# Local attention of a four-stage kernel: residual through TensorE, exponentials in PSUM, a moved normalisation

## The chip, the cores and the metric

One core of one Trainium2 chip runs the whole program. The metric is the device time of one execution in microseconds; lower is better. All arithmetic that matters here is in fp32.

## The reference, cut to what matters

The input x has 16 sequences of 64 tokens with 512 channels, seen as 1024 rows of 512. Four sublayers follow one another, each of the form `x = x + tanh(gate) * sublayer(layernorm(x))`: windowed attention over context, a routed LoRA layer, rotary attention, a quantised gated MLP. Only the first one is touched. Cut to its core it is:

```python
q = pointwise(Wq, bq, layernorm(x))        # B, C, T
k = pointwise(Wk, bk, ctx); v = pointwise(Wv, bv, ctx)
dots = einsum('bhdt,bhdtw->bhtw', qh, k_win) * hd ** -0.5   # 16 shifted windows of the 512 positions
attn = softmax(dots, axis=-1)
out = einsum('bhtw,bhdtw->bhdt', attn, v_win)
x = x + tanh(g_xattn[0]) * (pointwise(Wo, bo, out))
```

The channels mixed by Wq, Wk, Wv and Wo are the 64 tokens of a sequence; the positions over which the 16-wide window slides are the 512 columns. So a tile is 128 rows (two sequences) by 512 columns.

## The kernel before, in words

`windowed_attention` handles eight tiles, one in each step s of a loop that is written out by hand for every engine; the others wait through semaphores. The engines of a step work on different tiles: in step s the scores of tile s are computed, the softmax and the weighted values of tile i = s-1, and the output of tile s-2. In the first two steps and the last two some of this is absent.

Every engine executes its own instructions strictly in the order written. What matters here:

- **VectorE**: row maxima of the 16 scores (L511), scores minus maximum (L514, out of the PSUM tile T2 into the SBUF tile `att`), the first of three parts of the products of q and k for tile s (L307), sums of the exponentials out of `att` (L520), reciprocal (L521), the normalised weights (L522, in `att`), the second part of the products, `add_output` of tile s-2 (L498: the projected output in PSUM bank M, times the gate, plus x with its bias; then the sums for the next sublayer's layernorm, L678), the third part of the products, `statistics` of tile s+2 (L475 to L477), sixteen products of a spread window and the values (L540), and `normalise` of tile s+2 (L483).
- **ScalarE**: exponentials (L445, in place in `att`), copies of keys and values of tile s+1 out of PSUM (L395, L400), the high fp32r parts of the weights (L421), the turned-back weights (L428), the scores out of PSUM (L435), the queries (L408, L409) and `biased` (L415: x plus the gated output bias).
- **GpSimd**: the fourth part of the products (L307), the low parts of the weights (L347), the reciprocal root for layernorm (L341), and pairwise sums of the sixteen products (L372).
- **TensorE**: `output` of tile s-2 (L593: eight fp32 products with Wo, accumulated in M), keys and values of tile s+1 (L559), turning back the first half of the weights (L613), half of the head sums (L581), turning back the second half, then the sixteen spread windows (L629), among which the other head sums, the queries of tile s+1 (L566) and the turned scores of tile s (L603) are placed. Each spread window after the first three waits until VectorE has used an earlier one.

An fp32 product with 512 columns is two MATMUL instructions in the trace; the eight of `output` show as x16. After the last tile VectorE finishes the statistics of all rows, and every engine waits for the next sublayer to begin.

Of the kernel before, what the change touches and what calls it, by code (L numbers as in the profile page):

```python
# [25 lines left out]
P = 128  # L26
# [192 lines left out]
def windowed_attention(nc, a, g):  # L219
# [3 lines left out]
    with ExitStack() as ctx:  # L223
        def sb(name, shape, dt=F32):
            return ctx.enter_context(nc.sbuf_tensor(name, shape, dt))

        def sem(name):
            return ctx.enter_context(nc.semaphore(name))
# [2 lines left out]
        w4 = sb("w4", [P, 4, P])  # L231
        bias = sb("bias", [P, 4])
        gbo = sb("gbo", [P, 1])
        graw = sb("graw", [P, 4])
        sel = sb("sel", [P, 2, 32])
        spread_f = sb("spread_f", [P, GW, P])
# [26 lines left out]
        var_ready = sem("var_ready")  # L263
        rstd_ready = sem("rstd_ready")
        xn_ready = sem("xn_ready")
        xb_ready = sem("xb_ready")
        q_done = sem("q_done")
        q_ready = sem("q_ready")
        kv_done = sem("kv_done")
# [106 lines left out]
        @block.scalar  # L376
        def _(act):
            act.dma_start(bias[:, :], a["bias"]).then_inc(small_landed, 16)
            act.dma_start(graw[:, :], a["gates"].partition_broadcast(P)).then_inc(small_landed, 16)
            act.dma_start(sel[:, :, :], a["sel"].rearrange("p (a b) -> p a b", a=2)).then_inc(tables_landed, 16)  # L380
            act.dma_start(ident[:, :], a["ident"]).then_inc(tables_landed, 16)
            act.dma_start(spread_f[:, :, :], a["spread"].rearrange("p (w c) -> p w c", w=GW)).then_inc(tables_landed, 16)
            act.wait_ge(small_landed, 32)
            act.activation(gate[:, :], graw[:, :], ACT.Tanh).then_inc(gate_ready, 1)
            act.wait_ge(gate_ready, 1)
            act.activation(gbo[:, :], bias[:, 3:4], ACT.Copy, scale=gate[:, 0:1]).then_inc(gate_ready, 1)
            act.wait_ge(pad_zeroed, 2)

            def keys_values(i):

                act.wait_ge(kv_done, 2 * i + 1)
                if i >= 2:
                    act.wait_ge(prod_ready, PART_LAST * (i - 1))
                    act.wait_ge(last_prod_ready, i - 1)
                act.activation(kpad[:, i % 2, PAD_L:PAD_L + D], RING[0], ACT.Identity, bias=bias[:, 1:2])\  # L395
                   .then_inc(kv_ready, 1)
                act.wait_ge(kv_done, 2 * i + 2)
                if i >= 3:
                    act.wait_ge(r_ready, WIN * (i - 2))
                act.activation(vpad[:, i % 3, PAD_L:PAD_L + D], RING[1], ACT.Identity, bias=bias[:, 2:3])\  # L400
                   .then_inc(kv_ready, 1)

            def queries(i):

                act.wait_ge(q_done, i + 1)
                if i >= 1:
                    act.wait_ge(last_prod_ready, i)
                act.activation(q[:, :], QB, ACT.Identity, bias=bias[:, 0:1]).then_inc(q_ready, 1)  # L408
                act.activation(QB, QB, ACT.Identity, bias=bias[:, 0:1]).then_inc(q_ready, 1)  # L409

            def biased(i):

                act.wait_ge(xn_ready, i + 1)
                act.wait_ge(gate_ready, 2)
                act.activation(x[:, i, :], x[:, i, :], ACT.Identity, bias=gbo[:, 0:1]).then_inc(xb_ready, 1)  # L415

            def high_half(i, h):

                if i >= 1:
                    act.wait_ge(back_done, 2 * (i - 1) + h + 1)  # L420
                act.activation(stack[:, :, 2 * h:2 * h + 2, 0, :], half_windows(h), ACT.Copy).then_inc(hi_ready, 1)  # L421

            def turned_half(i, h):

                act.wait_ge(back_done, 2 * i + h + 1)
                if i >= 1:
                    act.wait_ge(spread_done, WIN * (i - 1) + HALFW * (h + 1))
                act.activation(turned[:, 2 * h:2 * h + 2, :], T2, ACT.Copy).then_inc(turned_ready, 1)  # L428

            def scores_out(i, grp):  # L430

                act.wait_ge(prod_used, 2 * i + grp + 1)
                if i >= 1 and grp == 0:
                    act.wait_ge(fwd_done, i)
                act.activation(sc[:, grp, :], S, ACT.Copy).then_inc(sc_ready, 1)  # L435

            keys_values(0)
            queries(0)
            act.wait_ge(tables_landed, 48)
            act.activation(spread[:, :, :], spread_f[:, :, :], ACT.Copy).then_inc(spread_ready, 1)  # L440
            for s in range(NT + 1):
                i = s - 1
                if s >= 1:
                    act.wait_ge(shifted, s)
                    act.activation(att[:, :, :, :], att[:, :, :, :], ACT.Exp, scale=float(LHD) ** -0.5)\  # L445
                       .then_inc(exp_ready, 1)
                if s + 1 < NT:
                    keys_values(s + 1)
                if s >= 1:
                    act.wait_ge(att_ready, s)  # L450
                    high_half(i, 0)
                    high_half(i, 1)
                    turned_half(i, 0)
                    turned_half(i, 1)
                if s < NT:
                    scores_out(s, 0)
                    scores_out(s, 1)
                    if s + 1 < NT:
                        queries(s + 1)
                    biased(s)  # L460


        @block.vector
        def _(dve):
# [26 lines left out]
                    dve.wait_ge(prod_used, 2 * (i - 1) + part // 2 + 1)  # L491
                products(dve, QB, i, part).then_inc(prod_ready, 1)

            def add_output(i):

                dve.wait_ge(out_done, i + 1)
                dve.wait_ge(xb_ready, i + 1)
                dve.scalar_tensor_tensor(x[:, i, :], M, gate[:, 0:1], x[:, i, :], ALU.mult, ALU.add).then_inc(x_ready, 1)  # L498
                dve.wait_ge(x_ready, i + 1)
                row_sums(dve, g, st, i)  # L500

# [4 lines left out]
            for s in range(NT + 2):  # L506
                i = s - 1
                if 1 <= s <= NT:

                    dve.wait_ge(fwd_done, s)  # L510
                    link(dve.tensor_reduce(mx[:, :, :], T_win.rearrange("p b w h -> p b h w"), AX.X, ALU.max))  # L511
                    if s >= 2:
                        dve.wait_ge(lo_ready, 2 * i)
                    dve.tensor_tensor(att[:, :, :, :], T_win, mx[:, :, :].unsqueeze(2).broadcast_to([P, D // P, WIN, BH]),  # L514
                                      ALU.subtract).then_inc(shifted, 1)
                if s < NT:
                    part_of_products(s, 0)
                if 1 <= s <= NT:
                    dve.wait_ge(exp_ready, s)
                    link(dve.tensor_reduce(sm[:, :, :], att[:, :, :, :].rearrange("p b w h -> p b h w"), AX.X, ALU.add))  # L520
                    link(dve.reciprocal(rs[:, :, :], sm[:, :, :]))  # L521
                    dve.tensor_tensor(att[:, :, :, :], att[:, :, :, :],  # L522
                                      rs[:, :, :].unsqueeze(2).broadcast_to([P, D // P, WIN, BH]), ALU.mult)\
                       .then_inc(att_ready, 1)
                if s < NT:
                    part_of_products(s, 1)
                if s >= 2:
                    add_output(s - 2)
                if s < NT:
                    part_of_products(s, 2)  # L530
                if s + 2 < NT:
                    statistics(s + 2)
                if 1 <= s <= NT:
                    for n, w in enumerate(ORDER):
                        if i >= 1 and n % 4 == 0:
                            dve.wait_ge(rsum_ready, 4 * (i - 1) + n // 4 + 1)
                        if n == 0:
                            dve.wait_ge(kv_ready, 2 * i + 2)
                        dve.wait_ge(spread_done, WIN * i + n + 1)
                        dve.tensor_tensor(r[:, w, :], RING[(2 + n) % 3], vpad[:, i % 3, w:w + D], ALU.mult)\  # L540
                           .then_inc(r_ready, 1)
                if s + 2 < NT:
                    normalise(s + 2)

            row_variances(dve, g, st)

# [1 line left out]
        def _(pe):  # L548
# [37 lines left out]
            def output(i):  # L586

                if i >= 1:
                    pe.wait_ge(x_ready, i)
                for pair in range(WIN // 4):  # L590
                    pe.wait_ge(rsum_ready, 4 * i + pair + 1)
                    for w in (2 * pair, 2 * pair + 1):
                        last = pe.matmul(M, w4[:, 3, :], r2[:, w, :], start=(w == 0), stop=(w == WIN // 2 - 1))  # L593
                last.then_inc(out_done, 1)

            def scores_turned(i):
# [1382 lines left out]
```

## Time and profile before

| | us |
|---|---|
| median of 3 runs | 1127.34 (1126.8 to 1127.9) |
| the profiled execution, its own time | 1127.6 |
| its span, first to last instruction | 1125.8 |
| windowed attention within it | from 0 to about 257 |

The profile is of one execution. A row of the timeline gives the start and the length of an instruction or of a run of like instructions, then in square brackets how long the engine had been idle before it and who released it. A row of a group gives the count, the busy time, the mean length of one, and the idle time before them. "PEclk" is the granted TensorE clock, as tenths or as a share of 2.4 GHz; its two levels are 1.2 and 2.4 GHz.

### The profile page before, as it was taken

What the parts mean: (1) busy time and instruction counts of PE and PEld (TensorE: products, weight loads), DVE (VectorE), ACT (ScalarE), POOL (GpSimd) and SP (SyncE); (2) the same over time, 40 slices, a digit from 0 to 9 for tenths busy, and PEclk for the clock granted to TensorE, in tenths of its full rate; (3) what the DMA queues carried; (4) which work ended last, traced back from release to release, by engine and by line L of the source; (5) the groups of instructions that cost most, each with busy time, mean ns of one, the idle gap of its engine ahead of it and who ended that gap; (6) DMA issues with size and microseconds to landing.
All of it is one profiled execution on the core that took longest, in us unless ns stands there. A gap on an engine that the chain in (4) does not pass through costs nothing. (4 is left out here: it accounts for less than half of the span.)

```text
span 1125.8 us, 13687 instructions
## 1 busy us (share of the span) xinstructions
PE 1020.1 (91%) x4696; PEld 734.5 (65%) x4696; DVE 722.2 (64%) x1101; ACT 426.7 (38%) x1225; POOL 543.8 (48%) x382
## 2 busy tenths in 40 slices
PE   5688888788578999999999999999999977999998
PEld 1333333345356777777777777777777756888787
DVE  4899998858756777777777777765655544232223
ACT  3233332213212454655455545455354533222121
POOL 3466665545524675766657767763333103132121
PEclk9899998868788999999999999999999998999999
DMA  7000000000230333443333434431010006120001
GB/s 268 1 0 1 1 1 1 1 0 20 65 94 11 122 123 95 129 142 99 115 108 123 138 119 150 169 108 48 28 39 2 1 1 185 47 57 15 1 0 75
DMA packets 60965, 75.93 MB, mean 67 GB/s; under 512 B 8445, under 2 KB 44069, under 8 KB 60889
## 3 DMA queue, kind: packets, MB, share of 16 engines
q1 hardware_dynamic: 56032, 57.66, 16.1%
q0 software_dynamic: 4144, 17.04, 4.8%
q8 instruction: 38, 0.62, 0.2%
q10 hardware_dynamic: 720, 0.36, 0.1%
q14 instruction: 31, 0.25, 0.1%
HBM read 64.37 MB, written 10.68 MB: 67 GB/s over the span
## 5 line engine op out<-in xcount | busy, mean ns | idle before, releaser
L1308 POOL TENSOR_TENSOR shared<-shared 128x512 f32<-128x512 f32 x64 | 83.5, 1305 | 147.8 <-DVE shared L1461 147.1
L1380 ACT ACTIVATE c_xn<-c_xn,c_mn 128x64 f32<-128x64 f32 x256 | 85.9, 337 | 107.5 <-DVE c_mn L1475 107.5
L754 PE MATMUL ps<-woh,oh 128*128 128x512 f32 x256 | 103.7, 405 | 4.7 <-DVE ol L1487 4.7
L754 PE MATMUL ps<-xh,wqh 128*128 128x512 f32 x256 | 106.6, 416 | 0.4 <-DVE shared L1461 0.4
L372 POOL TENSOR_TENSOR r<-r 128x1024 f32<-128x1024 f32 x32 | 77.2, 2411 | 51.2 <-DVE r L540 51.1
L756 PE MATMUL ps<-woh,ol 128*128 128x512 f32 x256 | 101.3, 396 | 0.0
L755 PE MATMUL ps<-wol,oh 128*128 128x512 f32 x256 | 101.1, 395 | 0.0
L756 PE MATMUL ps<-xh,wql 128*128 128x512 f32 x256 | 100.5, 392 | 0.0
L755 PE MATMUL ps<-xl,wqh 128*128 128x512 f32 x256 | 99.9, 390 | 0.0
L1459 DVE TENSOR_TENSOR shared<-ps,cs 128x512 f32<-128x512 f32 x80 | 55.1, 689 | 68.9 <-PE ps L756 68.9
L540 DVE TENSOR_TENSOR r<-ps,vpad 128x512 f32<-128x512 f32 x128 | 79.3, 683 | 28.3 <-PE ps L629 28.3
L867 DVE TENSOR_SCALAR qraw<-qraw,nib 128x344 int32<-128x344 int32 (+2 forms) x43 | 78.9, 1835 | 10.9 <-DMA qraw<-in_gate_qweight 3.6
L1390 ACT ACTIVATE c_xn<-c_xn,c_rs 128x64 f32<-128x64 f32 x256 | 68.2, 338 | 38.5 <-DVE c_rs L1483 38.5
L1492 DVE SCALAR_TENSOR_TENSOR x<-ps,gate,x 128x512 f32<-128x512 f32 x64 | 48.0, 750 | 52.2 <-PE ps L756 51.6
L1592 PEld LDWEIGHTS ps<-shared 128*128 128x128 f32 x512 | 66.3, 193 | 10.1 <-issue 6.6
L1592 PE MATMUL ps<-shared 128*128 128x64 f32 x512 | 65.4, 271 | 4.8 <-POOL shared L1308 3.8
L754 PE MATMUL ps<-xh,wh 128*128 128x512 f32 (+1 forms) x176 | 68.7, 390 | 0.6 <-POOL wl L1741 0.6
L1487 DVE TENSOR_TENSOR ol<-ps,oh 128x512 fp32r<-128x512 f32 x64 | 44.1, 689 | 38.2 <-ACT oh L1404 38.2
L1741 POOL TENSOR_TENSOR wl<-wf,wh 128x512 fp32r<-128x512 f32 (+1 forms) x22 | 28.6, 1322 | 82.7 <-ACT wh L1751 82.7
L756 PE MATMUL ps<-xh,wl 128*128 128x512 f32 (+1 forms) x176 | 68.5, 389 | 0.0
L755 PE MATMUL ps<-xl,wh 128*128 128x512 f32 (+1 forms) x176 | 68.5, 389 | 0.0
L1404 ACT ACTIVATE oh<-ps 128x512 fp32r<-128x512 f32 x64 | 38.0, 594 | 74.3 <-PE ps L1617 74.3
(173 smaller groups left out, 2430.2 us busy)
## 6 DMA issues: line engine op xcount, KB each, us to landing
stage<-in_wq SPq DMA_DIRECT2D x16, 512.0 KB, 4.1
stage<-in_wo SPq DMA_DIRECT2D x16, 512.0 KB, 3.9
w_wide<-dq SPq DMA_DIRECT2D x32, 172.0 KB, 2.8
wf<-w_wide SPq DMA_DIRECT2D x20, 256.0 KB, 3.1
qraw<-in_gate_qweight SPq DMA_DIRECT2D x16, 172.0 KB
qraw<-in_up_qweight SPq DMA_DIRECT2D x16, 172.0 KB
qraw<-in_down_qweight SPq DMA_DIRECT2D x10, 256.0 KB
w_down<-dq SPq DMA_DIRECT2D x10, 256.0 KB, 2.7
```

The lines of the kernel that those rows point to most:

```text
L372: pool.tensor_tensor(r2[:, 2 * m:2 * m + 2, :], r[:, w:w + 2, :], r[:, w + GW:w + GW + 2, :], ALU.add).then_inc(rsum_ready, 1)
L540: dve.tensor_tensor(r[:, w, :], RING[(2 + n) % 3], vpad[:, i % 3, w:w + D], ALU.mult)\
L754: pe.matmul(dst, lh, rh, start=(first and c == 0), stop=False)
L755: pe.matmul(dst, lh, rl, start=False, stop=False)
L756: last = pe.matmul(dst, ll, rh, start=False, stop=(final and c == chunks - 1))
L867: dve.tensor_scalar(raw, raw, g["nib"][0:rows, 0:1], 15, ALU.logical_shift_right, ALU.bitwise_and).then_inc(g["qn_ready"], 1)
L1308: pool.tensor_tensor(qT[:, h * TPH:(h + 1) * TPH, :, p - 1, :], turn(ra), turn(rb), ALU.add)\
L1380: act.activation(part, part, ACT.Exp, scale=-1.0, bias=mn[:, c % 2, u:u + 1], accum_out=sm[:, c % 2, u:u + 1]).then_inc(exp_ready, 1)
L1390: last = act.activation(pr[:, c % 2, u * C:(u + 1) * C], s[:, c % 2, u * C:(u + 1) * C], ACT.Copy, scale=rs[:, c % 2, u:u + 1])
L1459: dve.tensor_tensor(A, bank, cs[:, 0, :].unsqueeze(1).broadcast_to([P, nb, C]), ALU.mult)
L1492: dve.scalar_tensor_tensor(x[:, i, :], ps[:, WO[c % 2], :], gate[:, 1:2], x[:, i, :], ALU.mult, ALU.add)\
L1592: last = pe.matmul(dst[:, u * C:(u + 1) * C], qT[:, i, k, 2 * hp:2 * hp + 2, :].rearrange("p h t -> p (h t)"), kT[:, i * P + k * C:i * P + ...
```

## The change

The residual no longer goes through VectorE. TensorE starts the accumulation in bank M with x itself, through the identity, and then adds the eight products with a copy of Wo that was multiplied by the gate beforehand (`wo_gated`, made once by ScalarE). ScalarE takes M out into x with the gated bias added (`output_out`), placed behind the exponentials and ahead of the keys and values of the next tile. `biased` is gone, and VectorE keeps only the sums for the next layernorm (`next_sums`). The scores minus the maximum and the exponentials now stay in PSUM, in T2; the sums read them there, and only the normalised weights are written to `att`. `statistics` of tile s+2 moves ahead of `next_sums`, and `normalise` of tile s+2 moves from behind the sixteen products to ahead of them.

```diff
--- before.py
+++ after.py
@@ -231,6 +231,7 @@
         w4 = sb("w4", [P, 4, P])
         bias = sb("bias", [P, 4])
         gbo = sb("gbo", [P, 1])
+        wo_gated = sb("wo_gated", [P, P])
         graw = sb("graw", [P, 4])
         sel = sb("sel", [P, 2, 32])
         spread_f = sb("spread_f", [P, GW, P])
@@ -263,7 +264,6 @@
         var_ready = sem("var_ready")
         rstd_ready = sem("rstd_ready")
         xn_ready = sem("xn_ready")
-        xb_ready = sem("xb_ready")
         q_done = sem("q_done")
         q_ready = sem("q_ready")
         kv_done = sem("kv_done")
@@ -408,11 +408,10 @@
                 act.activation(q[:, :], QB, ACT.Identity, bias=bias[:, 0:1]).then_inc(q_ready, 1)
                 act.activation(QB, QB, ACT.Identity, bias=bias[:, 0:1]).then_inc(q_ready, 1)
 
-            def biased(i):
-
-                act.wait_ge(xn_ready, i + 1)
-                act.wait_ge(gate_ready, 2)
-                act.activation(x[:, i, :], x[:, i, :], ACT.Identity, bias=gbo[:, 0:1]).then_inc(xb_ready, 1)
+            def output_out(i):
+
+                act.wait_ge(out_done, i + 1)
+                act.activation(x[:, i, :], M, ACT.Identity, bias=gbo[:, 0:1]).then_inc(x_ready, 1)
 
             def high_half(i, h):
 
@@ -438,15 +437,19 @@
             queries(0)
             act.wait_ge(tables_landed, 48)
             act.activation(spread[:, :, :], spread_f[:, :, :], ACT.Copy).then_inc(spread_ready, 1)
-            for s in range(NT + 1):
+            act.wait_ge(w4_landed, 16)
+            act.activation(wo_gated[:, :], w4[:, 3, :], ACT.Copy, scale=gate[:, 0:1]).then_inc(gate_ready, 1)
+            for s in range(NT + 2):
                 i = s - 1
-                if s >= 1:
+                if 1 <= s <= NT:
                     act.wait_ge(shifted, s)
-                    act.activation(att[:, :, :, :], att[:, :, :, :], ACT.Exp, scale=float(LHD) ** -0.5)\
+                    act.activation(T2, T2, ACT.Exp, scale=float(LHD) ** -0.5)\
                        .then_inc(exp_ready, 1)
+                if s >= 2:
+                    output_out(s - 2)
                 if s + 1 < NT:
                     keys_values(s + 1)
-                if s >= 1:
+                if 1 <= s <= NT:
                     act.wait_ge(att_ready, s)
                     high_half(i, 0)
                     high_half(i, 1)
@@ -457,7 +460,6 @@
                     scores_out(s, 1)
                     if s + 1 < NT:
                         queries(s + 1)
-                    biased(s)
 
 
         @block.vector
@@ -491,11 +493,8 @@
                     dve.wait_ge(prod_used, 2 * (i - 1) + part // 2 + 1)
                 products(dve, QB, i, part).then_inc(prod_ready, 1)
 
-            def add_output(i):
-
-                dve.wait_ge(out_done, i + 1)
-                dve.wait_ge(xb_ready, i + 1)
-                dve.scalar_tensor_tensor(x[:, i, :], M, gate[:, 0:1], x[:, i, :], ALU.mult, ALU.add).then_inc(x_ready, 1)
+            def next_sums(i):
+
                 dve.wait_ge(x_ready, i + 1)
                 row_sums(dve, g, st, i)
 
@@ -509,27 +508,29 @@
 
                     dve.wait_ge(fwd_done, s)
                     link(dve.tensor_reduce(mx[:, :, :], T_win.rearrange("p b w h -> p b h w"), AX.X, ALU.max))
-                    if s >= 2:
-                        dve.wait_ge(lo_ready, 2 * i)
-                    dve.tensor_tensor(att[:, :, :, :], T_win, mx[:, :, :].unsqueeze(2).broadcast_to([P, D // P, WIN, BH]),
+                    dve.tensor_tensor(T_win, T_win, mx[:, :, :].unsqueeze(2).broadcast_to([P, D // P, WIN, BH]),
                                       ALU.subtract).then_inc(shifted, 1)
                 if s < NT:
                     part_of_products(s, 0)
                 if 1 <= s <= NT:
                     dve.wait_ge(exp_ready, s)
-                    link(dve.tensor_reduce(sm[:, :, :], att[:, :, :, :].rearrange("p b w h -> p b h w"), AX.X, ALU.add))
+                    link(dve.tensor_reduce(sm[:, :, :], T_win.rearrange("p b w h -> p b h w"), AX.X, ALU.add))
                     link(dve.reciprocal(rs[:, :, :], sm[:, :, :]))
-                    dve.tensor_tensor(att[:, :, :, :], att[:, :, :, :],
+                    if s >= 2:
+                        dve.wait_ge(lo_ready, 2 * i)
+                    dve.tensor_tensor(att[:, :, :, :], T_win,
                                       rs[:, :, :].unsqueeze(2).broadcast_to([P, D // P, WIN, BH]), ALU.mult)\
                        .then_inc(att_ready, 1)
                 if s < NT:
                     part_of_products(s, 1)
+                if s + 2 < NT:
+                    statistics(s + 2)
                 if s >= 2:
-                    add_output(s - 2)
+                    next_sums(s - 2)
                 if s < NT:
                     part_of_products(s, 2)
                 if s + 2 < NT:
-                    statistics(s + 2)
+                    normalise(s + 2)
                 if 1 <= s <= NT:
                     for n, w in enumerate(ORDER):
                         if i >= 1 and n % 4 == 0:
@@ -539,8 +540,6 @@
                         dve.wait_ge(spread_done, WIN * i + n + 1)
                         dve.tensor_tensor(r[:, w, :], RING[(2 + n) % 3], vpad[:, i % 3, w:w + D], ALU.mult)\
                            .then_inc(r_ready, 1)
-                if s + 2 < NT:
-                    normalise(s + 2)
 
             row_variances(dve, g, st)
 
@@ -587,10 +586,13 @@
 
                 if i >= 1:
                     pe.wait_ge(x_ready, i)
+                else:
+                    pe.wait_ge(gate_ready, 3)
+                pe.matmul(M, ident[:, :], x[:, i, :], start=True, stop=False)
                 for pair in range(WIN // 4):
                     pe.wait_ge(rsum_ready, 4 * i + pair + 1)
                     for w in (2 * pair, 2 * pair + 1):
-                        last = pe.matmul(M, w4[:, 3, :], r2[:, w, :], start=(w == 0), stop=(w == WIN // 2 - 1))
+                        last = pe.matmul(M, wo_gated[:, :], r2[:, w, :], start=False, stop=(w == WIN // 2 - 1))
                 last.then_inc(out_done, 1)
 
             def scores_turned(i):
```

## Rows read from the trace of the kernel before

**Rows 1.** The page, parts 1 and 2: TensorE's busy time; granted clock in 40 slices.

```profile
PE 1020.1 (91%) x4696; PEld 734.5 (65%) x4696; DVE 722.2 (64%) x1101; ACT 426.7 (38%) x1225; POOL 543.8 (48%) x382
...
PEclk9899998868788999999999999999999998999999
```

**Rows 2.** Stretch table, one step: busy PE, PEld, DVE, ACT, POOL; clock; DMA; GB/s.

```profile
110.00:137.70 27.70, 23.05 (x95) 10.88 (x94) 25.24 (x31) 8.60 (x12) 16.93 (x9) 0.94 0.00 1
```

**Rows 3.** Timeline of the same step, 110 to 145: start us, us, engine, line.

```profile
110.04 1.22 DVE L511 TENSOR_REDUCE mx<-ps 128x64 f32<-128x1024 f32 x1
...
117.13 1.22 DVE L522 TENSOR_TENSOR att<-att,rs 128x1024 f32<-128x1024 f32 x1
...
118.39 1.15 ACT L421 ACTIVATE stack<-att 128x512 fp32r<-128x512 f32 x2 [0.88 <-DVE att L522]
...
120.42 1.93 PE L613 MATMUL ps<-ident,stack 128*128 128x128 f32 x8 [3.64 <-POOL stack L347]
...
120.47 0.74 DVE L498 SCALAR_TENSOR_TENSOR x<-ps,gate,x 128x512 f32<-128x512 f32 x1
...
122.28 2.71 PE L581 MATMUL ps<-prod,sel 128*32 128x512 f32 x16
...
124.92 1.09 PE L613 MATMUL ps<-ident,stack 128*128 128x128 f32 x8
...
126.38 3.68 DVE L540 TENSOR_TENSOR r<-ps,vpad 128x512 f32<-128x512 f32 x6 [1.25 <-PE ps L629]
...
135.74 7.03 PE L593 MATMUL ps<-r,w 128*128 128x512 f32 x16
...
137.29 0.54 DVE L483 TENSOR_SCALAR xn<-x,mv,rstd 128x512 f32<-128x512 f32 x1
...
137.74 1.22 DVE L511 TENSOR_REDUCE mx<-ps 128x64 f32<-128x1024 f32 x1
...
142.61 1.88 PE L559 MATMUL ps<-ctxt,w 128*128 128x512 f32 x4
...
143.67 0.69 ACT L395 ACTIVATE kpad<-ps,bias 128x512 f32<-128x512 f32 x1 [2.36 <-PE ps L559]
...
144.53 0.69 ACT L400 ACTIVATE vpad<-ps,bias 128x512 f32<-128x512 f32 x1 [0.17 <-PE ps L559]
```

**Rows 4.** Groups by line, first 340 us: count, busy us, mean ns, idle before.

```profile
L511 DVE TENSOR_REDUCE mx<-ps 128x64 f32<-128x1024 f32 x8 | 9.7, 1217 | 3.8 <-PE ps L603 3.8
...
L520 DVE TENSOR_REDUCE sm<-att 128x64 f32<-128x1024 f32 x8 | 15.0, 1872 | 1.1 <-ACT att L445 1.1
...
L408 ACT ACTIVATE q<-ps,bias 128x512 f32<-128x512 f32 x8 | 5.5, 688 | 13.3 <-PE ps L566 13.3
...
L409 ACT ACTIVATE ps<-ps,bias 128x512 f32<-128x512 f32 x8 | 5.2, 654 | 0.0
```

**Rows 5.** Timeline, TensorE at full clock and after a short gap.

```profile
65.00 1.16 PE L613 MATMUL ps<-ident,stack 128*128 128x128 f32 x8 [3.64 <-POOL stack L347]
...
73.36 1.07 PE L581 MATMUL ps<-prod,sel 128*32 128x512 f32 x8
...
923.59 0.50 PE L754 MATMUL ps<-woh,oh 128*128 128x512 f32 x1 [1.53 <-DVE ol L1487]
```

**Rows 6.** Timeline of the last steps, 187 to 260.

```profile
192.51 7.03 PE L593 MATMUL ps<-r,w 128*128 128x512 f32 x16
...
202.38 1.15 ACT L421 ACTIVATE stack<-att 128x512 fp32r<-128x512 f32 x2 [4.76 <-DVE att L522]
...
220.18 7.03 PE L593 MATMUL ps<-r,w 128*128 128x512 f32 x16
...
228.84 1.15 ACT L421 ACTIVATE stack<-att 128x512 fp32r<-128x512 f32 x2 [3.78 <-DVE att L522]
...
245.06 7.90 PE L593 MATMUL ps<-r,w 128*128 128x512 f32 x16
...
253.00 0.75 DVE L498 SCALAR_TENSOR_TENSOR x<-ps,gate,x 128x512 f32<-128x512 f32 x1 [6.79 <-PE ps L593]
```

## The prediction

> **What bounds the kernel now.** I read the page first: TensorE is busy for 91% of the span, and its granted clock is below full mainly in the first third [rows 1]. The change touches only windowed attention, the first 257 us or so, so what counts is how soon that stage ends; the stages behind it should keep their lengths. The stretch table of one middle step gives 27.70 us, of which VectorE is busy for 25.24 and TensorE for 23.05 [rows 2]. Neither is full, so the timeline has to show who waits for whom. It closes in three pieces [rows 3], for a step that goes from the row maxima at 110.04 to those at 137.74:
>
> - **(a)** from the start of `output` on TensorE (135.74) to the high parts of the weights on ScalarE (118.39, one step later 146.09): 10.35 us. The high parts wait for VectorE's L522; ScalarE had been idle for 0.88 us.
> - **(b)** from the high parts (118.39) to the first spread product (126.38): 7.99 us. Low parts on GpSimd, turning back on TensorE, head sums, turning back again, spread window. VectorE runs out of work here and idles for 1.25 us.
> - **(c)** from there to the next `output` (135.74): 9.36 us, paced by the sixteen spread products.
>
> The sum is 27.70. The point is what else lies beside (a). TensorE starts `output` at 135.74 without a wait, 16 instructions in 7.03 us, then keys and values at 142.61, and ScalarE's copy of the values runs from 144.53 to 145.22. ScalarE takes these copies ahead of the high parts. So TensorE and ScalarE could have delivered 0.87 us before VectorE did. In (b) TensorE pays for having been idle 3.64 us: the eight transposes L613 take 1.93 us and the head sums 2.71 [rows 3], where at 2.4 GHz they take 1.16 and, in two groups of eight, 2 x 1.07 [rows 5].
>
> **The change part by part.**
>
> *VectorE loses `add_output`*: 0.74 us per tile [rows 3], for the eight tiles. It lies in (b), ahead of the 1.25 us of idle time, which grows by as much. Cover gone costs nothing, as it is a removal: nothing for seven tiles. For the last tile see below.
>
> *`normalise` moves* from between the spread products and the maxima (137.29 to 137.74, 0.45 us of issue [rows 3]) into that idle stretch. `statistics` goes ahead of it so that GpSimd's root is ready; GpSimd issues it behind the two low parts either way, and `normalise` comes last in the queue of (b). The queue of (b) is then 0.74 shorter and 0.5 longer, so it still fits. VectorE gains 0.45 us in (a), for the six steps whose predecessor has a `normalise`.
>
> *The sums read PSUM*: the sum over `att` takes 1872 ns, the maximum over T2, with the same stride, 1217 ns [rows 4]. Bounds of the new sum: 1217 if the difference is the memory, 1872 if it is the addition. I take 1217, the row with the same operand: 0.65 us less per step, inside (a). [...] If the sum paid in PSUM, the two gains of 0.65 below fall away and the result is 1.3 us later.
>
> *Subtraction and exponential write PSUM.* No row has VectorE writing there; with SBUF as its output the subtraction is like L522, 1.22 us. For ScalarE the same copy takes 654 ns into PSUM and 688 into SBUF [rows 4]. Bounds for both together: 0.1 us faster to 0.3 us slower (half of the 0.65 that a changed operand makes in the sum); I take 0. In (a) VectorE is covered by what follows.
>
> *The identity product*: two more instructions at 7.03/16 = 0.43 us, 0.86 us, between the last spread window and the eight products. TensorE has no idle time there, so it pushes output, keys, values and ScalarE's two copies back by 0.86: the values' copy ends at 146.08 instead of 145.22. VectorE's L522 would now be done 0.45 + 0.65 = 1.1 us earlier, at about 145.0. So (a) is set by the values' copy and stays 10.35 us. **The gain on VectorE and the loss on TensorE cancel in the five steps 2 to 6.** Cost of the identity, from both sides: 0.43 (as one pass) to 1.71 (both passes at 1.2 GHz).
>
> *`output_out` on ScalarE*: about the 0.69 of L400 [rows 3], in place of the 0.7 of `biased`. It waits for TensorE's output, and behind it stand the copies of keys and values and then the high parts, on which GpSimd and TensorE wait. It can start at about 143.67 and ends at 144.36; the keys are ready at 143.67 + 0.86 = 144.53. It fits with 0.17 us to spare.
>
> *`wo_gated`*, one copy of 128 columns at the start, and TensorE's wait for it, one step later: hidden while ScalarE waits for the first scores. The wait for the low parts, moved from L514 to L522, is for the tile before and long over. 0.
>
> *The ends.* Step 1 has no `output`: the sums give -0.65. Step 7 has no keys and values: TensorE and ScalarE are done at 192.51 + 7.03 + 0.86 + 0.69 + 0.05 = 201.14, VectorE at 202.38 - 0.65 = 201.73; -0.65 again [rows 6]. Step 8: output of tile 6 leaves ScalarE at 220.18 + 7.03 + 0.86 + 0.69 + 0.05 = 228.81, against 228.84 before; 0. The last `output` starts at 245.06 when the spread windows are out, so the identity adds 0.86, and ScalarE's 0.69 replaces VectorE's 0.75: +0.80. Sum so far: -0.65 - 0.65 + 0.80 = **-0.5 us**.
>
> *TensorE's clock in (b).* TensorE's idle stretch before the transposes shrinks from 3.64 to 3.64 - 0.86 = 2.78 us in steps 2 to 6 and 8. After each of the stretches of 3.64 the clock fell to 1.2 GHz for part of (b) or all of it; after one of 1.53 us it did not [rows 3, 5]. 2.78 lies between. A step in which it holds saves (120.42 to 124.92, 4.50 us) - (1.09 + 2 x 1.07) = 1.3 us; VectorE, with 1.25 + 0.74 - 0.5 + 1.1 = 2.6 us idle there, doesn't take it back. I take three of the six, since 2.78 is a little nearer to 3.64 than to 1.53 but whatever is won in one step shifts the next: -3.9.
>
> **The sum** is -0.5 - 3.9 = -4.4 us against the profiled execution's own 1127.6 (span 1125.8 and 1.8 around it), which is 0.3 us over the median. Against the median: 1127.34 - 4.4 = **1122.9 us**, and its own range 1120.5 to 1125.
>
> **The rivals.**
>
> - *The clock never holds.* 2.78 us of idle time is as bad as 3.64. Then only -0.5 is left: **1126.8**, no difference that can be told. For it: every stretch of 3.64 fell, with nothing seen between. Against it: the lower clock lasted for only a part of (b) in most steps.
> - *The clock always holds.* In all six steps: 1127.34 - 0.5 - 7.8 = **1119.0**. Against it: in step 8 the transposes come in two batches with waits between. The Trainium skill (TensorE: Matmul & The Clock Gate, Why this matters for your kernels) advises against idle stretches between bursts of matmuls, since the clock falls after them; by it this is the outcome if 2.78 us is short enough.
> - *VectorE was the bound all along* and nothing on TensorE binds: 1.1 us in six steps and 0.65 in two, **1119.4**. Against it: the 0.87 us beside the values' copy are less than what VectorE gains.
> - *Slower: the identity product gates (a).* It stands ahead of all that ScalarE needs in the step. It decides once it costs more than 0.87 us: at 1.71 it adds 0.84 in five steps, 0.84 in step 8 and 1.65 at the end, less 1.3: 1127.34 + 5.4 = **1132.7**. For it: there is no slack left at all. Against it: the `output` of every step runs at 0.43 us per instruction.
> - *The sums don't get faster*, as it is the addition that is slow, and the clock doesn't hold: 1127.34 + 0.8 = **1128.1**.
>
> **How the numbers follow.** The forecast has 0.45, the clock never holding 0.27, always holding 0.12, VectorE as the bound 0.05, the slow sums 0.05, the identity as the gate 0.06. 0.2%, 2.3 us, is about what a measurement can tell from no change. Faster takes the first, the third and the fourth, 0.62; same takes the second and the slow sums, 0.31 with rounding; slower takes the last and 0.01 more, 0.07. The range goes from the always-holding clock to the slow sums: 1119.0 to 1128.1, and leaves out the identity as the gate and some of what a shifted clock in the later stages can do.
>
> **What would show it.** The maximum-to-maximum distance of a middle step: 27.7 with the clock low in (b), 26.4 with it held. L520 at about 1.22 us. VectorE's idle time before the first spread product: 2.6 us where the clock fell. ScalarE's high parts no longer preceded by idle time that VectorE ended, but directly by the copy of the values. TensorE's idle stretch before the transposes: 2.8 us. Wrong would be: L520 still at 1.87; the high parts still waiting for VectorE; the stretch before the transposes much below 2.8; or the stages behind windowed attention changing their lengths by more than 1 us.

## The result and the profile after

| | before | after |
|---|---|---|
| median of 6 runs, us | 1127.62 (1126.8 to 1128.9) | 1122.28 (1119.7 to 1125.9) |
| ratio, with 95% interval | | 0.9953 (0.9934 to 0.9972) |
| profiled execution, its span | 1125.8 | 1117.9 |

Faster by 0.5%, 5.3 us in the medians. The runs of the changed kernel spread over 6.2 us, those before over 2.1, and the profiled one (1119.74) is the fastest of them, with the highest mean clock, 0.968; the other five had 0.961 to 0.965. The page after, its first line, TensorE's busy time and granted clock:

```profile
span 1117.9 us, 13689 instructions
...
PE 1019.2 (91%) x4712; PEld 731.4 (65%) x4712; DVE 713.8 (64%) x1093; ACT 426.2 (38%) x1226; POOL 541.5 (48%) x382
...
PEclk9899999999699999999999999999999998999999
```

The timeline of a middle step, answering to [rows 3]. The lines have moved: maxima L510, sum L517, normalised weights L521, high parts L420, turning back L615, head sums L580, spread products L541, identity L591, output L595, `output_out` L414, `normalise` L485.

```profile
108.09 1.22 DVE L510 TENSOR_REDUCE mx<-ps 128x64 f32<-128x1024 f32 x1
...
112.67 1.22 DVE L517 TENSOR_REDUCE sm<-ps 128x64 f32<-128x1024 f32 x1
...
114.47 0.69 ACT L414 ACTIVATE x<-ps,gbo 128x512 f32<-128x512 f32 x1 [2.86 <-PE ps L595]
...
114.51 1.22 DVE L521 TENSOR_TENSOR att<-ps,rs 128x1024 f32<-128x1024 f32 x1
...
116.18 0.69 ACT L400 ACTIVATE vpad<-ps,bias 128x512 f32<-128x512 f32 x1 [0.17 <-PE ps L558]
...
116.77 1.14 ACT L420 ACTIVATE stack<-att 128x512 fp32r<-128x512 f32 x2
...
118.79 1.61 PE L615 MATMUL ps<-ident,stack 128*128 128x128 f32 x8 [2.65 <-POOL stack L347]
...
120.33 3.04 PE L580 MATMUL ps<-prod,sel 128*32 128x512 f32 x16
...
121.64 0.54 DVE L485 TENSOR_SCALAR xn<-x,mv,rstd 128x512 f32<-128x512 f32 x1
...
123.30 1.09 PE L615 MATMUL ps<-ident,stack 128*128 128x128 f32 x8
...
124.76 3.68 DVE L541 TENSOR_TENSOR r<-ps,vpad 128x512 f32<-128x512 f32 x6 [2.58 <-PE ps L631]
...
134.15 1.02 PE L591 MATMUL ps<-x,ident 128*128 128x512 f32 x2
...
135.00 7.03 PE L595 MATMUL ps<-r,wo_gated 128*128 128x512 f32 x16
...
135.68 1.22 DVE L510 TENSOR_REDUCE mx<-ps 128x64 f32<-128x1024 f32 x1
...
144.38 1.14 ACT L420 ACTIVATE stack<-att 128x512 fp32r<-128x512 f32 x2
```

What to see: the step takes 27.59 us (108.09 to 135.68), and took 27.70 before. VectorE ends L521 at 115.73, but the high parts don't start until 116.77, with no idle time in their row: they come straight behind the values' copy (116.18). Before, ScalarE had idled 0.88 us there and VectorE had ended the wait. TensorE's idle stretch before L615 is 2.65 us, from 3.64, and its clock falls all the same: transposes 1.61 us, head sums 3.04. VectorE's idle time before the first spread product has doubled, from 1.25 to 2.58.

The groups that answer to [rows 4], and the two operations that now write PSUM:

```profile
L510 DVE TENSOR_REDUCE mx<-ps 128x64 f32<-128x1024 f32 x8 | 9.7, 1216 | 4.5 <-PE ps L605 4.5
...
L517 DVE TENSOR_REDUCE sm<-ps 128x64 f32<-128x1024 f32 x8 | 9.7, 1216 | 1.1 <-ACT ps L446 1.1
...
L511 DVE TENSOR_TENSOR ps<-ps,mx 128x1024 f32<-128x1024 f32 x8 | 9.9, 1233 | 0.3
...
L446 ACT ACTIVATE ps<-ps 128x1024 f32<-128x1024 f32 x8 | 8.1, 1008 | 35.9 <-DVE ps L511 35.9
```

The sum over PSUM takes 1216 ns instead of 1872. It is the same addition over the same stride, so the memory made the difference. The subtraction (1233 against 1224 ns for an output in SBUF) and the exponentials (1008 against 1057 from SBUF to SBUF) show nothing to pay for PSUM as an output.

Steps 6, 7 and the rest of the stage, from the row maxima to the last statistics, first before and then after, with a middle step ahead in the second. Columns as in [rows 2]; the share behind POOL is the granted clock.

```profile
165.62:194.06 28.44, 23.79 (x94) 11.00 (x93) 23.87 (x28) 8.60 (x12) 16.10 (x7) 0.88 0.00 1
...
194.06:221.50 27.44, 21.45 (x89) 9.64 (x88) 23.69 (x28) 5.95 (x8) 16.02 (x7) 0.88 0.00 1
...
221.50:255.43 33.93, 26.56 (x62) 13.36 (x60) 19.35 (x35) 4.25 (x5) 14.45 (x8) 0.75 0.00 0
```

```profile
108.09:135.68 27.59, 23.96 (x97) 11.02 (x96) 23.83 (x30) 8.49 (x12) 16.60 (x8) 0.94 0.00 1
...
163.28:190.77 27.49, 23.84 (x97) 11.30 (x96) 22.45 (x26) 8.48 (x12) 16.12 (x7) 0.94 0.00 1
...
190.77:216.88 26.11, 21.66 (x91) 9.45 (x90) 22.29 (x26) 5.98 (x8) 15.96 (x7) 0.93 0.00 1
...
216.88:249.41 32.53, 25.16 (x66) 11.74 (x64) 17.31 (x33) 5.47 (x7) 14.45 (x9) 0.95 0.00 0
```

These three pieces went from 28.44, 27.44 and 33.93 us to 27.49, 26.11 and 32.53, and their clock from 0.88, 0.88 and 0.75 to 0.94, 0.93 and 0.95. That is 3.7 us, the larger part of the 6.0 us that the stage gained in the profiled executions (it ends at 249.41 instead of 255.43). The end of the stage after, answering to [rows 6]:

```profile
226.09 1.09 PE L615 MATMUL ps<-ident,stack 128*128 128x128 f32 x8 [2.64 <-POOL stack L347]
...
239.97 7.03 PE L595 MATMUL ps<-r,wo_gated 128*128 128x512 f32 x16
...
247.03 0.69 ACT L414 ACTIVATE x<-ps,gbo 128x512 f32<-128x512 f32 x1 [15.68 <-PE ps L595]
...
247.75 0.69 DVE L680 BATCH_NORM_STATS2 stats<-x 128x6 f32<-128x512 f32 x1 [7.24 <-ACT x L414]
```

The first transposes of step 8 are at full clock (1.09 us), and so is the last output: 7.03 us instead of 7.90. `output_out` and the statistics follow at once.

### The profile page after: what moved, and what is told of

Same layout as the page of the kernel before. It is cut to its first block and busy times, and to the rows that moved or that the text cites. A ratio compares the mean times of both kernels' runs of the same rounds, so it can differ in the third digit from the quotient of the medians.

```text
span 1117.9 us, 13689 instructions
## 1 busy us (share of the span) xinstructions
PE 1019.2 (91%) x4712; PEld 731.4 (65%) x4712; DVE 713.8 (64%) x1093; ACT 426.2 (38%) x1226; POOL 541.5 (48%) x382
## 5 line engine op out<-in xcount | busy, mean ns | idle before, releaser
L541 DVE TENSOR_TENSOR r<-ps,vpad 128x512 f32<-128x512 f32 x128 | 79.4, 683 | 33.2 <-PE ps L631 33.2
```

## The experiments

All were timed beside the kernel before on the same chip, whose medians in the three groups of runs were 1127.39, 1128.02 and 1127.75. "Step" is the distance between row maxima in a middle step, one in which the clock did what it did in most middle steps of that kernel. (a), (b) and (c) are as in the prediction; in the kernels with an identity product (a) starts with that. The table comes from the timelines of the profiled executions.

| kernel | median us | ratio (95%) | (a) | (b) | (c) | step | TensorE idle before the transposes |
|---|---|---|---|---|---|---|---|
| before | | | 10.35 | 7.99 | 9.36 | 27.70 | 3.64 |
| after, again | 1122.03 | 0.9953 (0.9940 to 0.9965) | 10.23 | 7.99 | 9.39 | 27.6 | 2.65 |
| psum_only | 1116.96 | 0.9907 (0.9892 to 0.9921) | 9.68 | 7.99 | 9.36 | 27.0 | 2.97 |
| residual_only | 1124.21 | 0.9976 (0.9966 to 0.9986) | 10.33 | 7.94 | 9.39 | 27.7 | 2.78 |
| order_only | 1124.14 | 0.9970 (0.9960 to 0.9980) | 9.88 | 8.02 | 9.39 | 27.3 | 3.18 |
| no_residual | 1117.21 | 0.9903 (0.9888 to 0.9918) | 9.37 | 7.99 | 9.39 | 26.75 | 2.65 |
| kv_late | 1109.99 | 0.9838 (0.9825 to 0.9852) | 9.22 | 6.38 | 9.37 | 24.97 | 1.65 |
| fill2 | 1113.79 | 0.9876 (0.9861 to 0.9892) | 10.23 | 6.36 | 9.36 | 25.96 | 0.93 |
| fill_before | 1114.75 | 0.9890 (0.9873 to 0.9907) | 10.34 | 6.71 | 9.40 | 26.44 | 1.07 |
| best | 1103.46 | 0.9786 (0.9770 to 0.9803) | 9.23 | 6.38 | 9.37 | 24.98 | 0.80 |

In these steps (b) is 8.0 us where the clock fell, and 6.4 where it held, or 6.7 where VectorE then runs out of idle time. Other steps differ: where the clock stayed low for longer, (b) went up to 9.3.

**One part alone: exponentials in PSUM.** The subtraction in front of them also writes T2 here, as in the change; these are two of the lines.

```diff
-                    act.activation(att[:, :, :, :], att[:, :, :, :], ACT.Exp, scale=float(LHD) ** -0.5)
+                    act.activation(T2, T2, ACT.Exp, scale=float(LHD) ** -0.5)
...
-                    link(dve.tensor_reduce(sm[:, :, :], att[:, :, :, :].rearrange("p b w h -> p b h w"), AX.X, ALU.add))
+                    link(dve.tensor_reduce(sm[:, :, :], T_win.rearrange("p b w h -> p b h w"), AX.X, ALU.add))
```

Expected:

> The kernel before with only the subtraction, the exponentials and the sum moved to PSUM. Theory 1 (the chain decides: in a middle step VectorE ends (a) and the values' copy on ScalarE is 0.87 us ahead of it): the sum falls from 1872 to 1216 ns, 0.65 us is inside the 0.87, so each of the eight steps gets shorter by 0.65, about -5 us in all, and TensorE's idle stretch goes from 3.64 to 3.0 us. Rival (the result of the whole change came from TensorE's clock in the last steps and not from VectorE): the middle steps stay at 27.7 us and the time within 1 us of before.

Measured: 1116.96, better than the whole change by 5 us. Step 2 and a middle step in the stretch table:

```profile
54.12:79.88 25.76, 21.47 (x95) 10.11 (x94) 24.55 (x31) 8.54 (x12) 16.92 (x9) 1.00 0.00 0
...
106.78:133.82 27.04, 23.08 (x95) 10.85 (x94) 24.58 (x32) 8.54 (x12) 16.90 (x9) 0.94 0.00 1
```

The 0.65 us are there in every step (ScalarE's idle time before the high parts is 0.20 to 0.21 instead of 0.88). In step 2 the clock held, and the step took 25.76 us. Theory 1 gives half of the 10.4 us; by the profiled execution the rest is TensorE's clock, in step 2 and in the last three steps. The rival falls.

**One part alone: the residual.** The diff is the change's own, without the parts on PSUM and order.

Expected:

> The kernel before with only the residual moved to TensorE and ScalarE; exponentials in SBUF, statistics and normalisation where they were. Theory 1: VectorE's 0.74 us per tile lies ahead of its idle time and brings nothing, the identity product's 0.86 us is just inside the 0.87 us of slack, and the end costs 0.8: +0.8 us, less 1.3 for each step in which TensorE's clock no longer falls after an idle stretch of 2.8 us. Rival (VectorE's busy time paces the stage): 8 x 0.74, -5.9 us.

Measured: 1124.21, -3.2 us, where theory 1 had +0.8 less what the clock gives. The middle step stays at 27.7:

```profile
117.07 1.23 DVE L521 TENSOR_TENSOR att<-att,rs 128x1024 f32<-128x1024 f32 x1
...
117.62 0.69 ACT L400 ACTIVATE vpad<-ps,bias 128x512 f32<-128x512 f32 x1 [0.17 <-PE ps L558]
...
118.33 1.15 ACT L420 ACTIVATE stack<-att 128x512 fp32r<-128x512 f32 x2
...
120.37 1.97 PE L615 MATMUL ps<-ident,stack 128*128 128x128 f32 x8 [2.79 <-POOL stack L347]
```

VectorE's L521 ends at 118.30, the values' copy at 118.31, the high parts start at 118.33: the slack is used up to 0.02 us. The clock fell in every middle step. So the rival's -5.9 is refuted, and the 3.2 us are hardly from the middle steps. In the profiled execution the stage ended 1.5 us earlier, 1.2 of it behind the last row maxima, where the clock was low for less time; 2.2 us came from rotary attention, which is told of below.

**One part alone: the order.**

```diff
+                if s + 2 < NT:
+                    statistics(s + 2)
                 if s >= 2:
                     add_output(s - 2)
                 if s < NT:
                     part_of_products(s, 2)
                 if s + 2 < NT:
-                    statistics(s + 2)
+                    normalise(s + 2)
...
-                if s + 2 < NT:
-                    normalise(s + 2)
```

Expected:

> The kernel before with only statistics and normalisation of the tile after next moved ahead. Theory 1: the 0.45 us leave (a) in six steps and fit into 1.25 us of idle time in (b): -2.7 us. Rival (VectorE's busy time paces the stage): nothing is removed, 0.

Measured: 1124.14, -3.25 us, and about 0.4 per middle step, near the 0.45 expected.

Expected of the changed kernel beside them:

> The changed kernel once more, beside its three parts. Theory 1: less than the sum of its parts, since identity product and values' copy gate (a) once VectorE is faster; 1122 to 1123 us. Rival: the parts add up.

Measured: 1122.03. The parts bring 10.4, 3.2 and 3.2 us alone and 5.4 together, so they don't add up.

**The change without its residual part.**

```diff
-                pe.matmul(M, ident[:, :], x[:, i, :], start=True, stop=False)
...
+                dve.scalar_tensor_tensor(x[:, i, :], M, gate[:, 0:1], x[:, i, :], ALU.mult, ALU.add).then_inc(x_ready, 1)
```

Expected:

> The changed kernel with the residual as it was before (VectorE adds the output, no identity product); exponentials in PSUM and the new order stay. Theory 1: VectorE is 1.1 us earlier in (a) but the values' copy is only 0.87 us ahead of where it was, so a middle step takes 27.70 - 0.87 = 26.8 us, and the end doesn't pay 0.8: 1115 to 1116 us, faster than the changed kernel by 5 or 6. Rival (the residual's way through TensorE helps, as it takes 0.74 us per tile off VectorE): slower than the changed kernel.

Measured: 1117.21, a step 26.75 (27.70 - 0.87 = 26.83 was expected), and ScalarE's values' copy ends where the high parts begin. The residual's way through TensorE costs the changed kernel about 5 us.

**What gates (a).** Two kernels lengthen TensorE's piece, one takes it off the chain.

Expected of one more product:

> The changed kernel with one more fp32 product of 512 columns on TensorE, into an unused bank, ahead of the identity product. Theory 1 (TensorE and ScalarE gate (a)): the full 0.86 us in each of steps 2 to 6 and 8 and at the end, and a little less than that in step 7, about +5.5 us, with the idle stretch before the transposes still 2.65 us. Rival (TensorE is not on the chain): below 1 us.

Measured: 1139.99, +18 us and not +5.5. The product had been given a wait of its own, for VectorE's last spread product, and its row shows it:

```profile
82.22 1.12 PE L641 MATMUL ps<-ctxt,ident 128*128 128x512 f32 x2 [1.51 <-DVE r L541]
```

1.51 us of waiting and 1.12 of the product come to 2.63, and a step grew by 2.65 (27.6 to 30.25 where the clock fell). The run says that the step passes on whatever is put ahead of (a), but not what 0.86 us cost, so it was repeated without the wait:

```diff
+                pe.matmul(M, ident[:, :], x[:, i, :], start=True, stop=True)
                 pe.matmul(M, ident[:, :], x[:, i, :], start=True, stop=False)
```

Expected:

> The changed kernel with the identity product made twice, the second one starting the accumulation anew, so that nothing but one fp32 product is added and no wait (the extra product before had brought a wait for VectorE's last spread product with it). Theory 1 (TensorE and ScalarE gate (a)): 0.86 us in each of steps 2 to 6 and 8 and at the end, 28.45 us where the clock falls and 26.8 where it holds; 1126 to 1128 us if the clock behaves as in the changed kernel. Rival (TensorE not on the chain, what cost 18 us was the wait alone): steps stay at 27.6, 1122 to 1123 us.

Measured: steps of 28.46 (clock fallen) and 26.82 (held), to 0.02 us as expected: the 0.86 us are paid in full. (Step 3 took 29.74, since the clock stayed low through all of (b).) The median, 1123.75 (0.9970, 0.9959 to 0.9982), is lower than expected. In the profiled execution the clock now held in steps 2 and 5, where it falls in the changed kernel. Steps 2 and 3 begin their transposes like this, after equal idle stretches:

```profile
63.77 1.09 PE L616 MATMUL ps<-ident,stack 128*128 128x128 f32 x8 [2.64 <-POOL stack L347]
...
90.57 1.97 PE L616 MATMUL ps<-ident,stack 128*128 128x128 f32 x8 [2.64 <-POOL stack L347]
```

The third kernel takes ScalarE's copies of keys and values out of the way of the high parts:

```diff
-                if s + 1 < NT:
-                    keys_values(s + 1)
...
                     high_half(i, 1)
+                if s + 1 < NT:
+                    keys_values(s + 1)
...
```

Expected:

> The changed kernel with ScalarE's copies of keys and values placed behind the high parts instead of ahead of them. Theory 1 (in the changed kernel identity product, output, keys, values and ScalarE's copies gate the high parts): VectorE decides again, (a) gets shorter by 1.0 us in steps 2 to 6, about -5 us against the changed kernel, and TensorE's idle stretch shrinks to 1.6 us, so the clock may hold for another 1.3 us per step. Rival (VectorE's own queue gates): no change, 1122 us.

Measured: 1109.99, and a step of 24.97 us:

```profile
113.06 1.15 ACT L420 ACTIVATE stack<-att 128x512 fp32r<-128x512 f32 x2 [0.60 <-DVE att L522]
...
115.10 1.09 PE L616 MATMUL ps<-ident,stack 128*128 128x128 f32 x8 [1.65 <-POOL stack L347]
...
117.97 1.09 PE L616 MATMUL ps<-ident,stack 128*128 128x128 f32 x8
...
119.44 3.68 DVE L542 TENSOR_TENSOR r<-ps,vpad 128x512 f32<-128x512 f32 x6
```

The high parts wait for VectorE again (0.60 us), (a) is 1.0 us shorter, TensorE idles 1.65 us only, and the clock holds in steps 2 to 6. In steps 2 to 5 the spread products start without idle time on VectorE: it is the bound now, in (a) and in (b).

**Does the residual help once VectorE is the bound?**

Expected:

> The copies of keys and values late, exponentials in PSUM, new order, but the residual on VectorE as before. Theory 1 (with the copies late VectorE is the bound everywhere, it doesn't idle in (b) at all): the 0.74 us of the addition and its gap come back, 24.97 + 0.8 = 25.8 us per middle step, about 3 us slower than with the residual on TensorE less the 0.8 of the end: 1112 to 1114. Rival (the residual through TensorE never helps): 1109 to 1110 us, as fast as or faster than the kernel with it.

Measured: 1114.80 (0.9882, 0.9866 to 0.9899), 4.8 us slower than kv_late and 0.8 over the expected range. The part that cost 5 us now brings 5. Two reasons are in the trace. In step 2 the clock held, and the step is 26.15 us, 1.2 longer than in kv_late, as VectorE adds the output again. (In step 6, which has no `statistics` and `normalise`, the clock held too and both kernels take 24.97.) And without the identity product TensorE idles 2.52 us instead of 1.65, and the clock falls in the other three middle steps (26.5 to 26.6 us).

**The clock.** Products into an unused bank, read by nobody, in TensorE's idle stretch:

```diff
+                    pe.wait_ge(r_ready, WIN * (s - 1))
+                    for _ in range(2):
+                        pe.matmul(RING[2], ident[:, :], ctxt[:, 0, :], start=True, stop=True)
                     turn_back(i, 0)
```

Expected:

> The changed kernel with two more fp32 products of 512 columns, 1.7 us, into an unused bank, in TensorE's idle stretch of 2.65 us before the transposes of steps 2 to 8. Theory 1 (the clock falls because of the idle stretch and costs 1.3 us in each middle step): the idle stretch is 0.9 us, the clock holds, step 2 to 6 take about 26.3 us, -7 to -9 us in all. Rival (transposes and head sums are slow for another reason): steps stay at 27.6.

```profile
113.37 1.88 PE L646 MATMUL ps<-ctxt,ident 128*128 128x512 f32 x4
...
116.18 1.09 PE L615 MATMUL ps<-ident,stack 128*128 128x128 f32 x8 [0.93 <-POOL stack L347]
...
117.20 1.92 PE L580 MATMUL ps<-prod,sel 128*32 128x512 f32 x16
```

Measured: 1113.79, -8.2 us against the changed kernel. Idle stretch 0.93 us, transposes 1.09, head sums 1.92, all at full clock; a step 25.97. A held clock is worth 1.62 us (27.59 - 25.97), not 1.3.

The same with three products in the kernel before. Expected:

> The kernel before with three fp32 products, 2.6 us, into an unused bank in TensorE's idle stretch of 3.64 us in steps 2 to 8, nothing else changed. Theory 1: the clock holds, but VectorE's idle time in (b) is only 1.25 us there, so a middle step can gain 1.25 at most and comes to 26.45 us; 1117 to 1120 in all. Rival (the idle stretch is not what makes the clock fall): 27.7 and 1127.

```profile
112.96 2.74 PE L644 MATMUL ps<-ctxt,ident 128*128 128x512 f32 x6
...
116.77 1.09 PE L613 MATMUL ps<-ident,stack 128*128 128x128 f32 x8 [1.07 <-POOL stack L347]
...
121.44 3.68 DVE L540 TENSOR_TENSOR r<-ps,vpad 128x512 f32<-128x512 f32 x6
```

Measured: 1114.75, a step 26.44 us (26.45 expected): VectorE has no idle time left before L540, so 1.25 us is all that a middle step can give. This one edit gains 13 us, over twice what the change did. That is more than the 1117 to 1120 expected: in the profiled execution the last two whole steps gained 2.8 and 2.3 us (28.44 to 25.64, 27.44 to 25.15).

**All of it.** kv_late, `output_out` behind the high parts in step 8, and such products wherever TensorE idles for long. Expected:

> The changed kernel, the copies of keys and values late, output_out behind the high parts in step 8, and fp32 products into an unused bank wherever TensorE idles for long: four in step 0, eight in step 1, one in steps 2 to 6, three in step 7, two and one in step 8. Theory 1 (each held clock is worth up to 1.6 us): middle steps stay at 24.97; steps 1, 7 and 8 get 1.6 to 2.3 us each, step 0 about 1: 1103 to 1106 us. Rival (the clock in the end steps is hidden behind other waits): 1109 to 1110, as without the products.

Measured: 1103.46, 2.1% faster than before and within the expected range. It beats both kernels.

## Why the prediction was right, and where not

The time was 1122.28, forecast 1122.9. What it said of (a) is right by its mechanism; that the total came out so close is in part luck, as the clock's share came in other steps than it gave. By its steps, on the chain from high parts to high parts, in the profiled executions:

- **TensorE and ScalarE take over (a)**, so that VectorE's gain brings nothing in steps 2 to 6: shown, with the identity at 0.86 us (135.00 - 134.15 = 0.85), the slack at 0.87 (residual_only, no_residual), and 0.1 us of gain per step where 0 was forecast, as two ScalarE instructions follow each other 0.1 us closer than their lengths.
- **The sum** at 1217: measured 1216. The Trainium skill (SBUF — State Buffer, Door 1: The DMA port swizzle) says of SBUF that each access that crosses to a new 16-byte line pays a penalty. The trace agrees: with 64 bytes between the elements the sum took 1872 ns, while L522, which reads the same tile in order, took 1224. What that section says of PSUM is about matmuls; VectorE's read of PSUM at the same stride shows no such penalty, at 1216.
- **The ends.** Step 1: high parts 1.29 us earlier (34.27 to 32.98), of which 0.67 were there before the first maxima (25.95 to 25.28; 25.58 in the repeated run); 0.62 for a forecast of 0.65. The 0.67 can't be credited to the change: over all the profiles the first maxima start between 24.7 and 28.1, at 28.0 in no_residual and 27.9 in kv_late. Step 7: maxima to high parts 8.32 to 7.68, 0.64 for 0.65. Step 8: 0.15 for 0. Last output: the identity was paid, but the products behind it ran 0.87 us faster at full clock, so from its start to the last sums (245.06 to 253.78, then 239.11 to 247.75) 0.1 us was gained where 0.8 should have been lost.
- **The clock: the step that failed in its place, though not in its sum.** "I take three of the six: -3.9." In both profiled executions of the changed kernel it fell in every one of steps 2 to 6, as in the rival that it never holds, and of the six it held only in step 8, for the first transposes. What it gave came in steps 6 to 8: (b) shorter by 1.30 (9.17 to 7.87), 0.69 (8.69 to 8.00) and 0.92 (7.71 to 6.79), and 0.87 in the last output, 3.8 in all. In steps 6 and 7 it fell before and after, and was low for less time; why, no run shows. That 3.8 and 3.9 agree is luck: the forecast's reason, idle stretches of 2.78 us that no longer cost the clock, is what twice_identity and no_residual show in single middle steps, not the changed kernel. And the price was low by a fifth, 1.62 for 1.3: the prediction took the sixteen head sums at full clock for 2 x 1.07 us, and where it held they take 1.92, with the second transposes 2.88 us behind the first (116.18 to 119.06 in fill2).

In the profiled execution the stage gained 6.0 us, and 1.9 more came from behind it: rotary attention, taken from the GpSimd root before it to the one behind it, took 599.2 us instead of 601.6, and the LoRA layer before it 0.6 more. No instruction of them was changed. Rotary attention took 599.1 in the repeated run, 599.2 in fill_before and no_residual, and 601.4 to 601.7 in kv_late, order_only, best and fill2, so it goes with no part of the change; the cause stays open. The forecast had named such a shift as a sign against it. What share it and the clock have in the medians is not shown, since only one execution of each set of runs was profiled, and in this one the fastest.

Of the rivals, "VectorE was the bound all along" is refuted by residual_only; that the identity product costs more than 0.87 us by the rows; and slow sums by L517. "Never holds" and "always holds" were both too simple: over the profiles, stretches of 0.8 to 1.7 us never cost the clock in a middle step, those of 3.2 (order_only) and 3.64 always did, and those of 2.5 to 3.0 did in all middle steps of some kernels, and in others in some steps and not in the next of the same execution. The Trainium skill (TensorE: Matmul & The Clock Gate, Why this matters for your kernels) advises against long idle stretches between bursts of matmuls, since the clock falls after them. The filled ones, 0.93 us and 1.62 us won per step, agree with it; but it warns only of stretches longer than those of 2.65 us, which cost the clock here in steps 2 to 6.

## What to carry to other kernels

Before work is taken off a busy engine, ask how late the next engine is that feeds the same instruction: here 0.87 us, and a change that took 1.1 us off the one and put 0.86 on the other gained 0.1 in a middle step. A part can cost 5 us or bring 5, depending on whether that gate stands (the residual with and without the late copies), so parts are to be timed alone and in the order in which the gates fall. And where TensorE idles for a few microseconds in each round of a loop, look at the rate of the matmuls behind the gap: filling it with products that nobody reads, one edit of four lines, gained 13 us here.

## What the runs showed of the hardware that was not expected

VectorE's sum over 1024 fp32 elements at a stride of 64 bytes (64 sums of 16) took 1872 ns from SBUF and 1216 from PSUM. Idle stretches of TensorE of 2.64 us let the clock fall to 1.2 GHz in step 3 of twice_identity and not in step 2, with the same instructions around them. In the last steps of the changed kernel the clock was low for much less time although the transposes and spread windows there were the same, behind an idle stretch of 2.64 us instead of 3.67: its mean from the maxima of step 8 to the end of the stage went from 0.75 to 0.95.
